# Query rows of four batches projected behind the last key and value rows, and GpSimd's row work in another order

## The edit

For batches 4 to 7 `qkv` projects keys and values alone (256 columns of 512). Their query columns are projected behind the last row, into banks of their own, with their own squares, norms, products and rotations. GpSimd folds the squares of row 2 ahead of the second half of the shifts and of all gathers of old cache rows, and issues these two by two in the first four rows. `square_sum(n)` moves from the middle of row n of `project` to its end. VectorE rotates row n-2 in turn n, where it rotated row n-1. x1T gets one buffer for each batch, and w2q takes half of the room of the squares (ysq).

```diff
@@ GpSimd
             channel_sums(0)
             shifted(0)
             channel_sums(1)
-            for b in range(B):
-                nc.gpsimd.indirect_dma_start(kv_old[:, b, :], None, d["cache"], ...
-            shifted(1)
             for n in range(B):
                 s = n % 2
                 if n + 2 < B:
                     channel_sums(n + 2)
+                if n == 0:
+                    shifted(1)
+                if n < NP:
+                    cached(2 * n)
+                    cached(2 * n + 1)
+                if n == B - 1:
+                    break
                 pool.wait_ge(s_qn, n + 1)
...
+            query_products(QL)
+            query_products(QL + 1)
             pool.wait_ge(s_newd[0], 16 * B // 2)
             pool.wait_ge(s_newd[1], 16 * B // 2)
             pool.wait_ge(s_old, 16 * B)
             for n in range(B):
                 written(n)
+                if n in (1, 2):
+                    query_products(QL + 1 + n)
@@ ScalarE
                 if n in (5, 6):
                     act.wait_ge(s_wclip, n - 4)
+                    if n == 6:
+                        act.wait_ge(s_sqs, B)
                     nc.scalar.activation((w1q, w2q)[n - 5][:]...
             squares(B - 1)
+            for m in range(QL, B):
+                query_squares(m)
@@ VectorE
                 normed(n)
                 if n == 0:
                     rotations()
+                if n >= 2:
+                    dve.wait_ge(s_rot, products_before(n - 1))
+                    rotate_keys(n - 2)
+                    if n - 2 < QL:
+                        rotate_queries(n - 2)
                 if n:
                     qk_norm(n - 1)
...
-                if n:
-                    dve.wait_ge(s_rot, 4 * n)
-                    rotate_keys(n - 1)
-                    if n < B - 1:
-                        rotate_queries(n - 1)
...
             rotate_keys(B - 1)
-            rotate_queries(B - 2)
-            dve.wait_ge(s_rot, 4 * B - 2)
-            rotate_queries(B - 1)
+            query_norm(QL)
+            query_norm(QL + 1)
+            rotate_queries(QL)
+            query_norm(QL + 2)
+            rotate_queries(QL + 1)
+            query_norm(QL + 3)
             nc.vector.tensor_copy(identb[:], ident).then_inc(s_qall, 1)
...
             low_keys(1)
+            rotate_queries(QL + 2)
+            rotate_queries(QL + 3)
@@ TensorE
+                cols = slice(first_head(n) * HD, 512)
                 for k in range(KD):
-                    last = nc.tensor.matmul(qkv_bank(n), x1T[:, n % 2, k, :], wqkv[:, k, :],
+                    last = nc.tensor.matmul(qkv_bank(n)[:, cols], x1T[:, n, k, :], wqkv[:, k, cols],
                                             start=k == 0, stop=k == KD - 1)
...
             for n in range(B):
                 project(n, 0, 10)
-                square_sum(n)
                 if n:
                     turned(n - 1)
                 project(n, 10, FT)
+                square_sum(n)
...
             queries(0)
             queries(1)
+            query_rows(QL)
             turned(B - 1)
+            query_rows(QL + 1)
             qkv(B - 1)
+            query_rows(QL + 2)
+            query_rows(QL + 3)
...
             pe.wait_ge(s_qn, B)
+            pe.wait_ge(s_qqn, B - QL)
             pe.wait_ge(s_qall, 1)
             keys(0)
```

More of the change, by code:

```diff
@@ L41 @@
 QK = (AH + AG) * HD
+QL = 4
+QW = AH * HD
 KV = 2 * AG * HD
@@ L195, in build @@
         s_qkv, s_sq, s_v, s_msq, s_rms, s_qn, s_rot, s_qk, s_qr = sems("qkv sq v msq rms qn rot qk qr")
+        s_q, s_qsq, s_qmsq, s_qrms, s_qqn, s_qrot = sems("q qsq qmsq qrms qqn qrot")
         s_qt, s_qte, s_qlo = sems("qt qte qlo")
@@ L269, in build @@
         x1 = sb("x1", [P, B, DM])
-        x1T = sb("x1T", [P, 2, KD, P])
+        x1T = sb("x1T", [P, B, KD, P])
         wqkv = sb("wqkv", [P, KD, 512])
@@ L304, in build @@
         w1q = sb("w1q", [P, KD, FF], BF16)
-        w2q = sb("w2q", [P, FFT, DM], BF16)
+        w2q = ysq[:, 0:8, :].rearrange("p c t -> p (c t)").bitcast(BF16).rearrange("p (c n) -> p c n", c=FFT)
         wss = sb("wss", [P, 2])
@@ L328, in qkv_bank, with first_head, products_before @@
             return bank[:, 3 if n == B - 1 else 7, :]
+        def first_head(n):
+            return 0 if n < QL else AH
+        def products_before(n):
+            return 4 * min(n, QL) + 2 * max(n - QL, 0)
         block = ctx.enter_context(nc.Block())
@@ L536, in channel_sums, with cached @@
                 nc.gpsimd.tensor_tensor(sqs[:, n % 2, :], ysq[:, 0, :], ysq[:, 1, :], ALU.add).then_inc(s_sqs, 1)
+            def cached(b):
+                nc.gpsimd.indirect_dma_start(kv_old[:, b, :], None, d["cache"],
+                                             bass.IndirectOffsetOnAxis(ap=keyi[:, 0, b:b + 1], axis=0),
+                                             bounds_check=CACHE_ROWS - 1, oob_is_err=False).then_inc(s_old, 16)
             channel_sums(0)
@@ L540, in _ @@
             channel_sums(1)
-            for b in range(B):
-                nc.gpsimd.indirect_dma_start(kv_old[:, b, :], None, d["cache"],
-                                             bass.IndirectOffsetOnAxis(ap=keyi[:, 0, b:b + 1], axis=0),
-                                             bounds_check=CACHE_ROWS - 1, oob_is_err=False).then_inc(s_old, 16)
-            shifted(1)
             for n in range(B):
@@ L555, in _, with query_products @@
                 for t, dst in enumerate((tsin, tcos)):
[L557 to L562, removed]
+                    for a, (lo, heads) in enumerate(((0, AH), (QW, AG))):
+                        if a or n < QL:
+                            nc.gpsimd.tensor_tensor(
+                                dst[:, s, lo:lo + heads * HD].rearrange("p (h e) -> p h e", e=HD),
+                                qn[:, s, lo:lo + heads * HD].rearrange("p (h e) -> p h e", e=HD),
+                                rot[:, t, n, a, :, :].rearrange("p u i -> p (u i)").unsqueeze(1).broadcast_to([P, heads, HD]),
+                                ALU.mult).then_inc(s_rot, 1)
+            def query_products(m):
+                pool.wait_ge(s_qqn, m - QL + 1)
+                pool.wait_ge(s_qr, 2 * m - 2)
+                for t, dst in enumerate((tsin, tcos)):
+                    nc.gpsimd.tensor_tensor(
+                        dst[:, m % 2, 0:QW].rearrange("p (h e) -> p h e", e=HD),
+                        qn[:, m % 2, 0:QW].rearrange("p (h e) -> p h e", e=HD),
+                        rot[:, t, m, 0, :, :].rearrange("p u i -> p (u i)").unsqueeze(1).broadcast_to([P, AH, HD]),
+                        ALU.mult).then_inc(s_qrot, 1)
             def written(b):
@@ L675, in squares, with query_squares @@
                     act.wait_ge(s_newd[s], 16 * (n // 2))
-                nc.scalar.activation(sq[:, s, :], qkv_bank(n)[:, 0:QK], ACT.Square).then_inc(s_sq, 1)
+                h0 = first_head(n)
+                nc.scalar.activation(sq[:, s, h0 * HD:QK], qkv_bank(n)[:, h0 * HD:QK], ACT.Square).then_inc(s_sq, 1)
                 nc.scalar.copy(kvrow[:, s, P:2 * P], qkv_bank(n)[:, QK:512]).then_inc(s_v, 1)
                 act.wait_ge(s_msq, n + 1)
-                nc.scalar.activation(rms[:, s, :], msq[:, s, :], ACT.Sqrt).then_inc(s_rms, 1)
+                nc.scalar.activation(rms[:, s, h0:AH + AG], msq[:, s, h0:AH + AG], ACT.Sqrt).then_inc(s_rms, 1)
+            def query_squares(m):
+                s = m % 2
+                act.wait_ge(s_q, m - QL + 1)
+                if m >= QL + 2:
+                    act.wait_ge(s_qmsq, m - QL - 1)
+                nc.scalar.activation(sq[:, s, 0:QW], bank[:, m, 0:QW], ACT.Square).then_inc(s_qsq, 1)
+                act.wait_ge(s_qmsq, m - QL + 1)
+                nc.scalar.activation(rms[:, s, 0:AH], msq[:, s, 0:AH], ACT.Sqrt).then_inc(s_qrms, 1)
             def weights_squared(a):
@@ L695, in _ @@
                 deviation(n)
+                if n:
+                    squares(n - 1)
                 if n == B - 1:
@@ L699, in _ @@
                         nc.scalar.copy(kq_hi[:, m, 2 * P:4 * P], bank[:, 1 + m, 0:2 * P]).then_inc(s_qte, 1)
-                if n:
-                    squares(n - 1)
                 act.wait_ge(s_x1t, n + 1)
-                if n >= 2:
-                    act.wait_ge(s_qkv, n - 1)
-                nc.scalar.copy(x1T[:, n % 2, :, :].rearrange("p k n -> p (k n)"), bank[:, 6, 0:DM]).then_inc(s_x1e, 1)
+                nc.scalar.copy(x1T[:, n, :, :].rearrange("p k n -> p (k n)"), bank[:, 6, 0:DM]).then_inc(s_x1e, 1)
                 if n + 2 < B:
@@ L974, in normed @@
                 acc, row, col = bank[:, 4 + n % 2, 0:DM], x1[:, n, :], slice(n, n + 1)
+                dve.wait_ge(s_wout, n + 1)
+                nc.vector.tensor_scalar(mu[:, col], bank[:, 4 + n % 2, DM:DM + 1], 1.0 / DI, None, ALU.mult).then_inc(s_dve, 1)
+                step.next()
                 dve.wait_ge(s_ss, n + 1)
```

(61 more changed lines are left out.)

## The program it belongs to

```python
x = x + ssm(lora_linear(x))        # the mixer: 32 heads of a decayed state scan, D_INNER = 2048
#   ssm: y = (y - y.mean(-1)) * rsqrt(y.var(-1) + 1e-5) * gamma + beta;  return y @ W_out.T
x = x + ffn(attention(x))
#   attention: q, k, v = x @ Wq.T, x @ Wk.T, x @ Wv.T      # 8 query heads, 4 key/value heads of 32
#     q, k = rms_norm(q) * (1 + q_scale), rms_norm(k) * (1 + k_scale), then rotated by position
#     k and v are written into a paged cache, and read back through block tables
#     scores over a window of 128 positions, softmax, @ v, @ Wo
#   ffn: ternary weights, inputs rounded to 8 bits, gelu between two products (1024 wide)
```

## Where the time went without the edit

| what | value |
|---|---|
| median of three runs (lowest, highest) | 536.47 us (533.27, 536.97) |
| the profiled execution's time / its span in the trace | 531.65 us / 529.8 us |
| busy over the span: TensorE, VectorE, ScalarE, GpSimd | 468.6, 344.0, 243.3, 159.3 us |
| 320 to 340 us: busy TensorE, GpSimd; granted clock | 14.14, 17.31 us; 0.91 |
| 350 to 360 us: busy TensorE, GpSimd; granted clock | 8.44, 6.28 us; 1.00 |
| 360 to 370 us: busy TensorE, GpSimd; granted clock | 10.00, 7.03 us; 1.00 |
| 400 to 410 us: busy TensorE, GpSimd; granted clock | 2.94, 3.73 us; 0.56 |

### One profiled run, no edit

The page is one execution under the profiler, slowest core; times in us unless marked ns, Lnnn a source line. Parts: engine busy times, 40 slices in busy tenths (PEclk is TensorE's granted clock), DMA queues, the critical chain, the costliest instruction groups (busy, mean ns, idle before and its releaser), DMA issues.

```text
span 529.8 us, 9523 instructions
## 1 busy us (share of the span) xinstructions
PE 468.6 (88%) x3499; PEld 388.5 (73%) x3506; DVE 344.0 (65%) x672; ACT 243.3 (46%) x491; POOL 159.3 (30%) x147
## 2 busy tenths in 40 slices
PE   5899999799999999999999969589982389888875
PEld 2479888689798898988988858468760278777753
DVE  1886798874855867558475455066775366788665
ACT  0253433334434344334343342342642388999931
POOL 0685999400000000000000078875762740000000
PEclk9999999899999999999999979799986599899995
DMA  8366114141141321512300082000000110000000
GB/s 271 157 202 212 42 40 158 40 149 71 46 169 40 100 98 43 194 40 71 127 0 1 1 299 71 20 10 12 10 11 30 50 45 1 2 11 20 12 12 30
DMA packets 14619, 38.64 MB, mean 73 GB/s; under 512 B 2869, under 2 KB 6457, under 8 KB 14208
## 3 DMA queue, kind: packets, MB, share of 16 engines
q1 hardware_dynamic: 13184, 35.98, 19.4%
q0 software_dynamic: 1408, 2.33, 1.8%
HBM read 36.96 MB, written 2.23 MB: 74 GB/s over the span
## 4 chain that ended last, share of the span: by engine, by line
PE 61%; DVE 10%; ACT 10%; POOL 7%; issue 7%; DMA 3%; SPq 1%; DVEq 0%; POOLq 0%; ACTq 0%
PE bank L1295 6%; PE bank L1275 6%; PE bank L1277 5%; PE bank L1278 5%; PE bank L1343 5%; PE bank L1310 4%; POOL ysq L532 3%; ACT nwt L734 3%; PE bank L1376 3%; PE bank L1324 3%; PE bank L1323 3%; PE bank L1322 3%; PE bank L1311 3%; PE bank L1312 3%; PE bank L1334 2%
## 5 line engine op out<-in xcount | busy, mean ns | idle before, releaser
L532 POOL TENSOR_TENSOR ysq<-ysq 128x1024 f32<-128x1024 f32 (+2 forms) x24 | 35.0, 1460 | 214.4 <-ACT ysq L662 213.2
L888 DVE TENSOR_TENSOR_SCAN decay<-dec_b,con 128x1024 f32<-128x1024 f32 x32 | 73.4, 2338 | 0.8 <-DMA dec_b<-dec_scratch 0.8
L928 DVE TENSOR_TENSOR ysum<-bank,xd 128x512 f32<-128x512 f32 x32 | 22.1, 691 | 65.1 <-PE bank L1343 34.9
L599 ACT COPY bcT<-bank 128x512 f32<-128x512 f32 x64 | 37.5, 587 | 58.1 <-PE bank L1278 58.1
L1376 PE MATMUL bank<-woutT,y_T 128*128 128x257 f32 x256 | 64.0, 408 | 0.0
L1376 PEld LDWEIGHTS bank<-woutT,y_T 128*128 128x128 f32 x256 | 52.5, 208 | 10.7 <-issue 2.9
L1275 PE MATMUL bank<-h0hi,wbc_hi 128*128 128x512 f32 x128 | 52.1, 407 | 3.6 <-DVE wbc_lo L899 3.1
L629 ACT ACTIVATE sz<-bank 128x512 f32<-128x512 f32 x32 | 19.1, 598 | 77.8 <-PE bank L1312 68.5
L1277 PE MATMUL bank<-h0lo,wbc_hi 128*128 128x512 f32 x128 | 50.5, 394 | 0.0
L1278 PE MATMUL bank<-h0hi,wbc_lo 128*128 128x512 f32 x128 | 50.3, 393 | 0.0
L916 DVE TENSOR_TENSOR gT<-bank,decay 128x512 f32<-128x512 f32 x64 | 40.9, 683 | 13.2 <-PE bank L1295 12.8
(11 more groups left out here) (235 smaller groups left out, 1079.0 us busy)
## 6 DMA issues: line engine op xcount, KB each, us to landing
dec_b<-dec_scratch SPq DMA_DIRECT2D x32, 512.0 KB, 5.0
wbc<-in_wbc SPq DMA_DIRECT2D x8, 512.0 KB, 3.5
wxz<-in_wxz SPq DMA_DIRECT2D x8, 512.0 KB, 3.5
woutT<-in_woutT SPq DMA_DIRECT2D x1, 2080.0 KB, 11.4
x<-in_x SPq DMA_DIRECT2D x2, 512.0 KB, 5.1
kv_new<-in_w SPq DMA_DIRECT2D x1, 1024.0 KB, 8.0
w_in<-in_w SPq DMA_DIRECT2D x1, 1024.0 KB, 10.0
newkv_scratch<-kvrow SPq DMA_DIRECT2D x8, 128.0 KB, 1.7
```

The source lines that it names most:

```text
L888: nc.vector.tensor_tensor_scan(decay[:, h, :], dec_b[:, h, :], eye, 0.0, ALU.mult, ALU.add).then_inc(s_scan, 1)
```

## A guess before measuring

The prediction took TensorE and GpSimd to set the pace between mixer and attention: 18 us gained in the rows less 4 behind them, 14 us off 536.5, giving 522.5 us, between 516 and 530.

## Timing with the edit

Run time went down by 2.6%.

The changed kernel takes 521.46 us (median of four runs, 520.34 to 522.69), where the kernel before took 535.63 on the same chip: a ratio of 0.9741, 95% interval 0.9697 to 0.9784. On another chip it took 523.06 against 533.16: 0.9789, interval 0.9743 to 0.9836. The profiled execution has a span of 519.6 us; that of before had 529.8. The kernel before, profiled, was one of its shorter executions: its timed runs had spans of 529.7 to 535.6.

What follows compares the result with a forecast made beforehand.

Steps and rivals of the forecast that it cites:

- The rows: Eight rows of `project`, paced by TensorE (about 69 us) and GpSimd (68 us): last row near 379 us, 18 us earlier.
- The sum: The forecast's total: 18 us gained in the rows less 4 us behind the last row, 14 us off 536.5.
- Behind the last row: Query products and two query norms precede the gathers of new rows, which start 15.5 to 16 us after the mean: 3 to 4 us back.
- The charge for the query products: Behind the last row, GpSimd first makes products of query rows 4 and 5, part of the 3 to 4 us back.
- The stand of 5.9 us: In row 2 TensorE stands 5.9 us for folded squares, behind eight gathers and a shift of 2.4 us.
- VectorE's waits for products: In the rows, VectorE no longer waits for GpSimd in the same turn; no separate size given.
- The half `qkv`: In the rows, a `qkv` of half the columns takes 0.9 us where the whole took 1.9.
- The last deviation: Behind the last row, w2q, which waits for all folds, can hold the last deviation for 1 us.
- products 6 and 7: In the attention, they delay later gathers, but each batch takes about 10 us and hides them.
- The prediction's rival: Folds and VectorE slow each other: rows gain only 3 us, query norms cost 10, giving 543 us; slower by over 1%: 0.03.

## Afterwards

### Why the prediction's total was right, and two of its terms were not

**The main cause.** The change shortens the stretch between the mixer and the attention, from the first matmul of the output projection to the first transposition of gathered keys, from 109.9 us to 98.2. That is 11.7 us less, beside a change in the time of 14.2 on one chip (535.6 to 521.5) and 10.1 on another (533.2 to 523.1). The greatest single part is GpSimd's order. With all eight gathers of old cache rows and a shift of 2.4 us put back ahead of the folds of row 2, and the rest of the change left in, TensorE stood 4.9 us ahead of row 2's sum (5.9 in the kernel before), the stretch was 5.4 us longer, and the kernel took 529.4 us, by its ratio to the kernel before 1.1 to 1.6% more than the whole change. The second part is the move of four batches' queries: with them back in the rows the stretch was 4.1 us longer and the kernel took 525.7 us, by the ratios 0.3 to 0.8% more.

**The order needs company.** Put into the kernel before by itself it removed the same stand, but the first step of the attention (`keys(0)`) came only 1.1 us earlier (531.9 us in all, 3.1 less). TensorE then stood 2.0 us in row 3 for squares folded behind two gathers, and behind the last row 2.8 us for the normalised row in place of 1.2; from that row's end to `keys(0)` it took 2.3 us more than before. In the changed kernel the 5 us last to the end. The kernel with all of the change but the queries' move has a stretch of 102.3 us, the order alone 108.8. The times of these two, 525.7 and 531.9 us on one chip, differ by about as much. So the rest of the change, above all the late rotation, the sum at the row's end and the further buffers, is worth about 6 us together beside the new order. The late rotation and the sum's place, each undone by itself in the whole change, cost the stretch 0.5 and 0.8 us; in the time they cost 0.2 to 0.7% and 0.8 to 1.3%, where each ratio is uncertain by about 0.5% either way. Which of the parts is needed stays open: no two of them were undone together.

**The rows were forecast 5 us too short.** The sum had the last row near 379 us, 74.3 behind the first matmul, from TensorE's work (69 us) and GpSimd's own (68 us). It took 79.7 us. Neither of the two terms was short: without the folds the rows took 69.2 us, and GpSimd's last sum of squares was done at 379.1, 3.7 us before TensorE took it up. What the sum left out is VectorE: operations of its on two operands in SBUF stood still while GpSimd worked, and these stand in the chain that normalises a row. In the changed kernel's timeline, VectorE, GpSimd, ScalarE and TensorE in row 2 and behind row 3:

```profile
333.31 2.61 DVE L1035 SCALAR_TENSOR_TENSOR nmr<-mu,rstd 128x1 f32<-128x1 f32 x1
...
337.55 0.48 DVE L1040 SCALAR_TENSOR_TENSOR x<-bank,rstd,x 128x256 f32<-128x256 f32 x1
...
339.95 0.21 ACT L716 ACTIVATE rms<-msq 128x12 f32<-128x12 f32 x1 [6.33 <-DVE msq L1097]
...
341.27 2.23 POOL L579 TENSOR_TENSOR rbuf<-rbuf,rot 128x256 f32<-128x256 f32 x4
...
341.48 4.34 DVE L1030 SCALAR_TENSOR_TENSOR nvar<-mu,msn 128x1 f32<-128x1 f32 x1
...
343.47 4.48 POOL L544 TENSOR_TENSOR ysq<-ysq 128x1024 f32<-128x1024 f32 x3
...
344.42 2.90 PE L1484 MATMUL bank<-wqkv,x1T 128*128 128x512 f32 x4
...
345.86 0.20 ACT L703 ACTIVATE std<-nvar 128x1 f32<-128x1 f32 x1 [1.74 <-DVE nvar L1030]
```

An operation on one number a partition takes 4.34 us, from the first product's time to the end of the first fold, at 345.8. With the folds left out the same operation takes 0.26 us at most, the rows 69.2 us and the kernel 513.4 (one run). An operation of 128x256 with one of its two tensors in a bank of PSUM (L1040) takes 0.48 us in every row, also at 337.55 beside a fold. The Trainium skill has this in "SBUF — State Buffer", section "Who interferes with whom": a VectorE instruction with both inputs in SBUF contends with a GpSimd instruction that reads SBUF. The trace agrees. By its section "SBUF: two separate sides", whichever of the two starts first holds the shared ports for the whole instruction; here the trace shows a hold that outlasts five GpSimd instructions in a row, four products and a fold. An earlier hold (333.31: 2.61 us for an operation that takes 0.16 without folds) kept ScalarE waiting 6.33 us for VectorE, and so made it late with the weights' squares. TensorE stood 2.9 us for them, where it stood 1.56 in the kernel before and 1.44 without folds, so about half of this stand is the folds' doing. It then worked at a lower clock, granted 0.67 of full speed from 344.4 to 347.1 us: a `qkv` took 2.90 us where others take 1.96. From row 3's sum of squares to row 4's it took 14.1 us, where the next rows take 9.1 and the same step without folds 10.9.

**Removing that wait alone bought nothing.** With the weights' sum half a row later, row 4 came 3.1 us sooner, but then a VectorE product of 128x2 met GpSimd's products and first fold and took 4.66 us in place of 0.72. TensorE stood 4.5 us in row 6, and the kernel took 525.5 us. The loss is a matter of what coincides, not of one wait.

**Behind the last row less came back than was charged.** The prediction charged 3 to 4 us there, for query norms and products ahead of the gathers of new rows. The first gather starts 14.4 us behind the last mean in place of 13.6, and not 15.5 to 16: 0.8 us came back. From the end of the last row to `keys(0)` it is even 18.6 us against 18.9, as VectorE now reads the last row's results at once and not 1.2 us late. The charge for the query products is real. The last row of keys is joined 2.6 us ahead of the first gather in the kernel before (407.84 to 410.46), and 5.0 us ahead of it in the changed one (392.42 to 397.39), where the gather follows directly on the products. The difference, 2.4 us, is an estimate of what the products cost. What the sum left out is that the way from the last mean to this joined row became 1.6 us shorter (11.0 to 9.4), although its root waits 0.9 us for ScalarE. The last `qkv`, on which this way hangs, took 1.13 us in place of 2.94, being half as wide and at the full clock. With queries in the rows and the rest of the change kept, the way from the end of the last row to `keys(0)` takes 21.6 us, and its last `qkv` 3.42 us, at a granted clock of 0.56. That is where the queries' move gains: 3.0 us there, 1.0 in the rows.

**What was right.** The stand of 5.9 us and its removal were. VectorE's waits for products ahead of joined keys fell from 18.8 us to 0.3 between 303 and 397 us. The half `qkv` takes 0.9 us by the forecast, 1.11 as the profile counts it. The last deviation was held by ScalarE's writing of w2q, by 1 us in the forecast; its variance was done at 383.55 and its root began at 384.46. That products 6 and 7 would hide behind the attention is not contradicted, but not shown closely either: from `keys(0)` to the end it took 118.0 and 116.9 us in the changed kernel, and 115.2, 117.3 and 117.0 in three kernels without them.

**How the total came out.** It was partly luck. From the first matmul to the last mean the sum had 18 us of gain and 12.5 came; behind the mean it had 4 us of loss and 0.8 came. So 14 us were forecast where the stretch gave 11.7. The remaining 2.5 us of the 14.2 that the time fell on the first chip lie outside the stretch, where the change does not explain them, and on the other chip the time fell by only 10.1. The prediction's rival, that folds and VectorE's work slow each other, named the term that was missing. It put it too high: 3 us gained in the rows, where 11.3 were.

### What to carry to other kernels

When GpSimd's work is made denser beside VectorE, price not only GpSimd's own time but every two-operand VectorE operation on the critical chain at the length of the GpSimd work that it can meet; an operation of 0.2 us became one of 4.3. A reordering that removes a stand may give it back a few rows later unless the waits behind it are loosened too, so follow the gain row by row to the end of the stage. Work moved behind a last row can pay by making that row's own chain shorter, even if it adds work there: here the narrower last `qkv` at the full clock made up for 1.6 of the 2.4 us that the products ahead of the gathers cost.

### What the runs showed of the hardware that was not expected

VectorE's two-operand operations can be held over several GpSimd instructions that follow each other: 4.34 us and 4.66 us over four products and one fold. Another, nmr (128x1), took 2.61 us in the changed kernel, to the end of one first fold, and 0.16 without folds. An operation with only one tensor in SBUF, the other in PSUM, took 0.48 us beside folds and without them. The last `qkv` of all columns took 3.42 us at a granted clock of 0.56, behind two stands of TensorE of some 2 us each, where it takes 1.96 at the full clock. The stretch between the mixer and the attention repeated to 0.1 us in two profiles of the changed kernel on two chips, while the ratio of the whole times to the kernel before moved by half a per cent; for steps of 1 to 5 us the profile was the finer measure.
